# Cross-attention and feed-forward, twice, on eight cores: weights by head group, half-row first queries, 64-row head pairs for the scores

## The chip, the cores and the metric

One Trainium2 chip, all 8 of its cores. Each core runs the same program on its own rows; nothing is exchanged between cores. The metric is the device time in microseconds (us) of the slowest core, as the median of several executions.

## What is computed

```python
x = x + xattn0(layernorm(x), ctx)    # 16 heads of 32: Q = xn @ Wq.T; K, V = ctx @ Wkv.T; softmax(Q K.T * SCALE) V @ Wo.T
x = x + ffn0(layernorm(x))           # relu(xn @ W_fc.T)**2 @ W_proj.T, then 5 steps of a spiking neuron, mean of spikes
x = x + xattn1(layernorm(x), ctx)    # one head of 512, biases on q, k and v
x = x + linear(layernorm(x))         # xn @ CB.T * (SCB / 127) + bias
```

`x` is (2, 2048, 512), the context is (2, 154, 256), all in float32. A core has 512 rows of `x` (four row tiles of 128) and the 154 context rows of its batch entry. The change lies in the first attention; the other three blocks are not touched.

## The kernel before

**Precision.** A float32 matrix product on TensorE is mostly made of three products of a reduced 32-bit type (`fp32r` in the trace). Each operand is split into a rounded part `_hi`, written by ScalarE (ACT, a cast), and a remainder `_lo`, written by VectorE (DVE) for activations and by GpSimd (POOL) for weights. `split_matmul` (line 89) adds hi*hi, hi*lo and lo*hi into one PSUM bank. Context products (keys and values of the first attention) are plain float32 products of two records each.

**The opening.** SyncE's queue issues the loads in this order (lines 303 to 314): the four tiles of `x`, the context, the key weights `wk0` (512 KB), the four row slices of the query weights (256 KB each, `weights` 0 to 3), the value weights, then the weights of the output projection. VectorE takes the statistics of all four row tiles as they land, then normalises the four tiles (`norm_apply`, line 588; GpSimd makes each tile's inverse deviation, `inverse_std`, line 345). TensorE turns each tile (`transpose_rows`, line 830), ScalarE and VectorE write the turned tile as `xt_hi` and `xt_lo`. TensorE then makes all keys (lines 842 to 848), the queries of head group 0 for all 512 rows (`q_part`, line 850, four times), and the values of the first 128 context rows (`values_of_first`, line 865).

**Keys.** 16 heads make 4 groups of 4. `k_hi` and `k_lo` are [128, 4, 616]: for each group, 4 x 154 columns, of which a head's 154 columns are nonzero only in that head's 32 partitions. The two tensors are zeroed first (lines 367 and 609), and then four casts and four subtractions of 32 partitions each fill the blocks (`keys_hi`, line 461; lines 623 to 629).

**The steps.** There are 16 steps `s`: group `g = s // 4`, row tile `t = s % 4`. `scores(s)` (line 881) makes 128 x 616 scores in two PSUM banks with six products of 308 columns, 128 rows deep. VectorE takes the maxima (`maxima`), ScalarE four exponentials with their sums (`exponents`), VectorE the reciprocals, GpSimd the products (`normalise`). `scores(s)` waits for the exponentials of step `s-2`; the exponentials of `s` wait for `normalise(s-2)`. Around the scores TensorE has, by fixed tables: the query parts of the next group (`Q_PARTS`, which are cast at `QUERIES_AT`), the turning of the probabilities (`PT_AT`), and the products with the values (`PV_AT`). At steps 4 to 7 ScalarE and GpSimd also split one weight of the output projection each (`weight_hi`, `weight_lo`). Every engine runs its own list in order; nothing passes a waiting instruction on the same engine.

**After the steps** follow the output projection, the second norm, the feed-forward block (from about 95 us) and the tail (from about 175 us), whose order is written out by hand.

Lines that the steps of the prediction touch: 41 and 42 (`Q_PARTS`, `QUERIES_AT`), 303 to 316 (loads), 354 to 374 and 395 to 399 (GpSimd's list), 461 to 480 and 505 to 516 (ScalarE's), 609 to 632 and 677 to 693 (VectorE's), 838 to 879 and 881 to 894 and 969 to 986 (TensorE's).

## Time and profile before

| | |
|---|---|
| runs | 228.41 us median of 3 (228.05 to 228.50) |
| the profiled execution | 229.56 us, span of its slowest core 228.0 us |
| spans of the eight cores | 224.6 to 228.0 us |
| TensorE busy | 202.8 us (89%) |
| VectorE, ScalarE, GpSimd busy | 138.6, 90.7, 112.1 us |
| first scores | 23.22 us after the start |
| last scores (step 15) | 64.28 us |

The span runs from the first to the last instruction of one core; the profiled execution's own time is 1.56 us above it. Busy shares are averages over stages with different limits, so the stage of the change is read from the timelines.

### The profile page before, as it was taken

The numbers are of one execution on the slowest core, as the hardware profiler recorded it, in microseconds if no ns is written. First come the engines' busy times: TensorE is split into PE (matmuls) and PEld (weight loads), VectorE is DVE, ScalarE is ACT, GpSimd is POOL, SyncE is SP. The second block draws the span as 40 slices with busy tenths as digits, with TensorE's granted clock in tenths as the row PEclk, the third lists the DMA queues.
The fourth block names the chain that finished last, engine by engine and source line by source line (L and its number), as shares of the span: only waits on it lengthen the run. The fifth ranks groups of instructions, "written<-read, shape, count | busy, mean of one in ns | idle before, by whom it ended". The sixth has DMA issues, their size and how long they took to land.

```text
span 228.0 us, 3734 instructions; the slowest of 8 cores (224.6 to 228.0 us)
## 1 busy us (share of the span) xinstructions
PE 202.8 (89%) x1012; PEld 161.2 (71%) x1012; DVE 138.6 (61%) x266; ACT 90.7 (40%) x250; POOL 112.1 (49%) x132
## 2 busy tenths in 40 slices
PE   0099999697999998899999999999999997699975
PEld 0095768366765847798888888888888885697765
DVE  6467477749693419927655542235549889746762
ACT  0086588657554010456755544454440112202210
POOL 5454158935446303379877764459773001203350
PEclk9999999889999999999999999999999999855999
DMA  5998001203700300015565455520000000000013
GB/s 109 266 342 232 1 1 50 92 0 111 304 4 3 92 0 0 0 49 166 164 179 142 138 139 133 150 90 0 0 3 0 0 1 3 0 1 0 0 48 139
DMA packets 9236, 17.97 MB, mean 79 GB/s; under 512 B 1280, under 2 KB 1664, under 8 KB 9088
## 3 DMA queue, kind: packets, MB, share of 16 engines
q1 hardware_dynamic: 9216, 17.73, 27.0%
q8 instruction: 9, 0.15, 0.3%
q14 instruction: 11, 0.09, 0.1%
HBM read 16.68 MB, written 1.05 MB: 78 GB/s over the span
## 4 chain that ended last, share of the span: by engine, by line
PE 70%; DVE 13%; issue 8%; DMA 3%; ACT 3%; POOL 1%; SPq 1%; DVEq 0%; ACTq 0%; POOLq 0%
PE psum_rows L91 11%; PE psum_rows L93 11%; PE psum_rows L92 11%; PE psum_q L93 5%; PE psum_q L92 5%; PE psum_q L91 5%; PE psum_o L91 3%; PE psum_o L93 3%; PE psum_o L92 3%; DMA x_rows<-x 3%; PE psum_o L913 2%; PE psum_o L916 2%; PE psum_tr L1055 2%; DVE minus_max L645 2%; DVE stats L581 2%
## 5 line engine op out<-in xcount | busy, mean ns | idle before, releaser
L492 ACT ACTIVATE exps<-psum_rows,bias_max 128x154 f32<-128x154 f32 x64 | 24.1, 390 | 15.5 <-DVE bias_max L648 14.6
L348 POOL TENSOR_SCALAR var_eps<-mean_var 128x1 f32<-128x1 f32 x16 | 3.5, 218 | 54.0 <-DVE mean_var L586 54.0
L386 POOL TENSOR_TENSOR probs<-exps,inv_sum 128x512 f32<-128x512 f32 x16 | 16.7, 1041 | 23.5 <-DVE inv_sum L683 21.9
L343 POOL TENSOR_TENSOR fc_lo<-raw,fc_hi 128x512 fp32r<-128x512 f32 x16 | 22.0, 1383 | 9.6 <-ACT fc_hi L447 9.6
L91 PE MATMUL psum_rows<-pr_hi,h_hi 128*128 128x512 f32 x64 | 25.4, 396 | 0.0
L93 PE MATMUL psum_rows<-pr_hi,h_lo 128*128 128x512 f32 x64 | 25.0, 391 | 0.0
L92 PE MATMUL psum_rows<-pr_lo,h_hi 128*128 128x512 f32 x64 | 24.9, 389 | 0.0
L343 POOL TENSOR_TENSOR pr_lo<-raw,pr_hi 128x512 fp32r<-128x512 f32 x16 | 21.6, 1356 | 6.5 <-ACT pr_hi L447 6.5
L607 DVE TENSOR_TENSOR h_lo<-hidden_rows,h_hi 128x512 fp32r<-128x512 f32 x16 | 14.9, 934 | 13.4 <-ACT h_hi L544 13.4
L645 DVE TENSOR_REDUCE minus_max<-psum_rows 128x4 f32<-128x616 f32 x16 | 12.8, 798 | 10.2 <-PE psum_rows L93 10.2
L655 DVE COPY pt<-psum_tr 128x512 f32<-128x512 f32 (+1 forms) x20 | 13.0, 685 | 5.1 <-PE psum_tr L903 5.0
L555 ACT CAST xt_hi<-psum_tr 128x512 fp32r<-128x512 f32 x8 | 4.7, 587 | 28.0 <-PE psum_tr L1055 28.0
L835 PE MATMUL psum_tr<-ident,xn 128*128 128x128 f32 x24 | 4.4, 326 | 12.5 <-DVE xn L594 12.5
L91 PE MATMUL psum_rows<-k_hi,q_hi 128*128 128x308 f32 x32 | 11.5, 360 | 4.3 <-DVE q_lo L607 4.0
L93 PEld LDWEIGHTS psum_rows<-pr_hi,h_lo 128*128 128x128 f32 x64 | 12.0, 188 | 2.8
L748 DVE SCALAR_TENSOR_TENSOR hidden_rows<-psum_o,hidden_rows 128x512 f32<-128x512 f32 x8 | 5.5, 690 | 13.9 <-ACT hidden_rows L538 13.9
L544 ACT CAST h_hi<-hidden_rows 128x512 fp32r<-128x512 f32 x16 | 9.9, 621 | 9.9 <-DVE hidden_rows L748 9.9
L92 PEld LDWEIGHTS psum_rows<-pr_lo,h_hi 128*128 128x128 f32 x64 | 12.0, 188 | 2.6
L91 PE MATMUL psum_o<-xt_hi,fc_hi 128*128 128x512 f32 (+1 forms) x36 | 13.5, 374 | 0.4 <-DVE hidden_rows L748 0.4
L91 PEld LDWEIGHTS psum_rows<-pr_hi,h_hi 128*128 128x128 f32 x64 | 12.0, 188 | 2.5
L91 PE MATMUL psum_q<-xt_hi,fc_hi 128*128 128x512 f32 (+1 forms) x36 | 13.3, 370 | 0.0
L93 PE MATMUL psum_q<-xt_hi,fc_lo 128*128 128x512 f32 (+1 forms) x36 | 13.3, 370 | 0.0
(160 smaller groups left out, 560.5 us busy)
## 6 DMA issues: line engine op xcount, KB each, us to landing
raw<-weights SPq DMA_DIRECT2D x44, 256.0 KB, 2.8
x_rows<-x SPq DMA_DIRECT2D x4, 256.0 KB, 4.2
wk_sb<-wk SPq DMA_DIRECT2D x2, 512.0 KB, 7.1
wv_sb<-wv SPq DMA_DIRECT2D x2, 512.0 KB, 8.0
wq_sb<-wq SPq DMA_DIRECT2D x1, 1024.0 KB, 10.3
out<-x_rows SPq DMA_DIRECT2D x3, 256.0 KB, 3.4
bv_rows<-bv SPq DMA_DIRECT2D x1, 256.0 KB, 10.0
scb_rows<-scb SPq DMA_DIRECT2D x1, 256.0 KB, 5.3
```

The costliest lines, as they stand in the source:

```text
L91: nc.tensor.matmul(out, stat[0], mov[0], start=start, stop=False)
L92: nc.tensor.matmul(out, stat[0], mov[1], start=False, stop=False)
L93: return nc.tensor.matmul(out, stat[1], mov[0], start=False, stop=stop)
L343: nc.gpsimd.tensor_tensor(lo, raw[:, j % RAW_RING], hi.bitcast(F32), ALU.subtract).then_inc(w_lo_done, 1)
L386: nc.gpsimd.tensor_tensor(first, tile[:, :, 0:P], scale.to_broadcast([P, GH, P]), ALU.mult)
L492: ins = nc.scalar.activation(exps[:, s % 2, h * CTX:(h + 1) * CTX], score_slot(s)[:, h // 2, (h % 2) * CTX:(h % 2 + 1) * CTX], ACT.Exp, bi ...
L544: nc.scalar.copy(h_hi[:, f % HELD], hidden_rows[:, f % 3]).then_inc(h_hi_done, 1)
L555: nc.scalar.copy(to, view(psum_turn[n])).then_inc(turn_hi_done[n], 1)
L607: nc.vector.tensor_tensor(to, source, hi.bitcast(F32), ALU.subtract).then_inc(done, 1)
L645: nc.vector.tensor_reduce(minus_max[:, s], score_slot(s).rearrange("p a (h c) -> p a h c", h=2), AX_X, ALU.max, negate=True).then_inc(max_ ...
L655: nc.vector.tensor_copy(pt[0:SIZE[b], (NB * g + b) % PT_RING], bank(turn)[0:SIZE[b]]).then_inc(tr_done, 1)
L748: nc.vector.scalar_tensor_tensor(out=hidden_rows[:, f % 3], in0=psum_fc[f % 2][:], scalar=0.0, in1=hidden_rows[:, f % 3], op0=ALU.max, op1 ...
```

## The change

1. **Loads.** The query weights come by head group: load `j` (0 to 3) takes the 128 columns of group `j` from all four row slices, in pieces of 512 bytes. The first stands right behind `x`, ahead of the context. `wk0` comes in two parts (group 0, then the others), then query weights 1, the value weights, query weights 2 and 3.
2. **Start of the engines.** GpSimd sets `ones` first; TensorE then runs 12 products of 128 x 128 on it, whose result nobody reads, and 2 more after each of the first two turned tiles. ScalarE runs one exponential on a 128 x 1 tile at the start. The two zeroings of the key tensors go.
3. **Norm.** VectorE normalises a tile as soon as the next tile's statistics are done.
4. **First queries in two row halves.** Rows 0 to 255 need only tiles 0 and 1; their product goes to one bank, that of rows 256 to 511 to another, after the scores of step 0.
5. **Keys** of group 0 first; those of groups 1 to 3 after the scores of step 1. The values of the first context rows come after the scores of step 2.
6. **Key layout.** `k_hi` and `k_lo` are [128, 4, 2, 154]: block `two` holds the keys of the heads of that parity, and zeros in the other heads' partitions, by a multiplication with a head mask while PSUM is read. A score product takes 64 partitions (two heads) and 308 columns; the two halves alternate and go to two banks.
7. **Tables.** Group 1's query parts run in steps 1 to 3 (steps 0 to 2 before); query weights 2 and 3 are split at steps 2 and 4, those of the output projection at steps 5 to 8.

```diff
-Q_PARTS = ((0,), (1, 2), (3,), ())
-QUERIES_AT = [2, 3, 3] + [None] * DRAIN
+HALF = ROWS // 2
+Q_PARTS = [((), (0,), (1, 2), (3,))] + [((0,), (1, 2), (3,), ())] * (NG - 2)
+QUERIES_AT = [3, 3, 3] + [None] * DRAIN
+WEIGHTS_AT = {2: 2, 4: 3, 5: 4, 6: 5, 7: 6, 8: 7}
...
-        k_hi, k_lo = pair("k0", [P, NG, GC], early)
+        k_hi, k_lo = pair("k0", [P, NG, 2, CTX], early)
...
+    def first_queries(half):
+        return (psum_q, psum_o)[half][:, 0:HALF]
+    def key_groups(part):
+        return range(0, 1) if part == 0 else range(1, NG)
+    def key_bank(part):
+        n = len(key_groups(part))
+        return (psum_rows[:, 0] if part == 0 else psum_tr[:, 1])[:, 0:n * CTX]
...
-            sp.dma_start(raw[:, j % RAW_RING], dram["weights"][j]).then_inc(raw_loaded[j % RAW_RING], 16)
+            to, source = raw[:, j % RAW_RING], dram["weights"][j]
+            if j < KT:
+                to = to.rearrange("p (k c) -> p k c", k=KT)
+                source = dram["weights"][0:KT, :, j * P:(j + 1) * P].rearrange("k p c -> p k c")
+            sp.dma_start(to, source).then_inc(raw_loaded[j % RAW_RING], 16)
 
         for t in range(T):
             sp.dma_start(x_rows[:, t], x_view[t]).then_inc(x_loaded[t], 16)
+        load_weight(0)
         sp.dma_start(ctx_sb[:], dram["ctx_t"]).then_inc(ctx_loaded, 16)
-        sp.dma_start(wk0[:], dram["wk0"]).then_inc(wk0_loaded, 16)
-        for j in range(KT):
-            load_weight(j)
+        for part in range(2):
+            groups = key_groups(part)
+            cols = slice(groups.start * P, groups.stop * P)
+            sp.dma_start(wk0[:, :, cols], dram["wk0"][:, :, cols]).then_inc(wk0_loaded[part], 16)
+        load_weight(1)
         sp.dma_start(wv0[:], dram["wv0"]).then_inc(wv0_loaded, 16)
-        for j in range(KT, RAW_RING):
+        for j in range(2, RAW_RING):
             load_weight(j)
...
-        nc.gpsimd.memset(k_hi[:].bitcast(F32), 0.0).then_inc(k_hi_zeroed, 1)
         for t in range(T):
             inverse_std("a", t)
+        weight_lo(0)
+        weight_lo(1)
         pool.wait_ge(ctx_loaded, 16)
         nc.gpsimd.tensor_copy(ctx_rest[:], ctx_sb[:, :, P:CTX].unsqueeze(2).to_broadcast([P, KC, GH, REST])
                               ).then_inc(rest_copied, 1)
-        for j in range(KT):
-            weight_lo(j)
...
-            if 4 <= s < 4 + NG:
-                weight_lo(KT + s - 4)
+            if s in WEIGHTS_AT:
+                weight_lo(WEIGHTS_AT[s])
...
+        def keys_hi(part):
+            act.wait_ge(k_filled, part + 1)
+            if part == 0:
+                act.wait_ge(mask_step, GH + 1)
+            for two in range(2):
+                nc.scalar.activation(keys_of(k_hi, part)[:, :, two], key_bank(part).rearrange("p (g n) -> p g n", n=CTX),
+                                     ACT.Copy, scale=head_mask[:, two:two + 1]).then_inc(k_hi_done, 1)
+        def first_queries_hi(half):
+            product_hi(q_filled, half + 1, q_hi[:, 0, half * HALF:(half + 1) * HALF], first_queries(half), q_hi_done)
+        act.wait_ge(table_in_set, 1)
+        nc.scalar.activation(table_in[:], table_in[:], ACT.Exp)
         rows_hi(("a", 0), 0)
         weight_hi(0)
         rows_hi(("a", 1), 1)
+        keys_hi(0)
+        rows_hi(("a", 2), 2)
+        first_queries_hi(0)
+        rows_hi(("a", 3), 3)
         weight_hi(1)
-        rows_hi(("a", 2), 2)
-        rows_hi(("a", 3), 3)
-        for n in range(2, KT):
-            weight_hi(n)
-        for h in range(GH):
-            keys_hi(h)
-        product_hi(q_filled, 1, q_hi[:, 0], psum_q[:], q_hi_done)
...
+            if s == 0:
+                first_queries_hi(1)
+            if s == 1:
+                keys_hi(1)
+            if s == 3:
                 values_copy()
-            if 4 <= s < 4 + NG:
-                weight_hi(KT + s - 4)
+            if s in WEIGHTS_AT:
+                weight_hi(WEIGHTS_AT[s])
...
+        def keys_lo(part):
+            for two in range(2):
+                dve.wait_ge(k_hi_done, 2 * part + 2)
+                nc.vector.scalar_tensor_tensor(out=keys_of(k_lo, part)[:, :, two],
+                                               in0=key_bank(part).rearrange("p (g n) -> p g n", n=CTX),
+                                               scalar=head_mask[:, two:two + 1],
+                                               in1=keys_of(k_hi, part)[:, :, two].bitcast(F32),
+                                               op0=ALU.mult, op1=ALU.subtract).then_inc(k_lo_done, 1)
+        def first_queries_lo(half):
+            cols = slice(half * HALF, (half + 1) * HALF)
+            product_lo(q_hi_done, half + 1, q_lo[:, 0, cols], first_queries(half), q_hi[:, 0, cols], q_lo_done)
+        dve.wait_ge(consts_set, 6)
+        nc.vector.tensor_copy(ones_r[:], ones[:]).then_inc(ones_ready, 1)
+        nc.vector.memset(head_mask[:], 0.0).then_inc(mask_step, 1)
+        dve.wait_ge(mask_step, 1)
+        for h in range(GH):
+            nc.vector.memset(head_mask[h * HD:(h + 1) * HD, h % 2:h % 2 + 1], 1.0).then_inc(mask_step, 1)
+        first_stats(0)
+        norm_moments("a", 0)
+        first_stats(1)
+        norm_moments("a", 1)
         norm_apply("a", 0)
+        first_stats(2)
+        norm_moments("a", 2)
         norm_apply("a", 1)
+        first_stats(3)
+        norm_moments("a", 3)
         norm_apply("a", 2)
+        rows_lo(("a", 0), 0)
+        rows_lo(("a", 1), 1)
         norm_apply("a", 3)
+        keys_lo(0)
+        rows_lo(("a", 2), 2)
+        first_queries_lo(0)
+        rows_lo(("a", 3), 3)
...
+            if s == 0:
+                first_queries_lo(1)
+            if s == 2:
+                keys_lo(1)
...
+        def warm(n):
+            for _ in range(n):
+                nc.tensor.matmul(psum_o[:, 0:P], ones[:], ones[:], start=True, stop=True)
+        def keys(part):
+            pe.wait_ge(ctx_loaded, 16)
+            pe.wait_ge(wk0_loaded[part], 16)
+            for i, g in enumerate(key_groups(part)):
+                for k in range(KC):
+                    mm = nc.tensor.matmul(key_bank(part)[:, i * CTX:(i + 1) * CTX], wk0[:, k, g * P:(g + 1) * P], ctx_sb[:, k],
+                                          start=(k == 0), stop=(k == KC - 1))
+            mm.then_inc(k_filled, 1)
...
+        def first_product(half, passes):
+            cols = slice(half * HALF, (half + 1) * HALF)
+            if passes[0] == 0:
+                pe.wait_ge(tr_done, 2 * (half + 1))
+                pe.wait_ge(w_hi_done, 1)
+            if 2 in passes:
+                weight_ready(pe, "wq", 0)
+            for k in range(KT):
+                for i in passes:
+                    w, x = ((wq_hi, xt_hi), (wq_hi, xt_lo), (wq_lo, xt_hi))[i]
+                    mm = nc.tensor.matmul(first_queries(half), w[:, 0, k * P:(k + 1) * P], x[:, k, cols],
+                                          start=(k == 0 and i == 0), stop=(k == KT - 1 and i == 2))
+            if passes[-1] == 2:
+                mm.then_inc(q_filled, 1)
...
+        pe.wait_ge(ones_set, 1)
+        warm(12)
+        pe.wait_ge(consts_set, 6)
+        transpose_rows("a", 0)
+        warm(2)
+        transpose_rows("a", 1)
+        warm(2)
+        transpose_rows("a", 2)
+        keys(0)
+        first_product(0, (0, 1))
+        first_product(0, (2,))
+        transpose_rows("a", 3)
+            pe.wait_ge(q_lo_done, 2)
...
-            if t == 0:
-                pe.wait_ge(q_lo_done, g + 1)
-            if s == 0:
-                pe.wait_ge(k_lo_done, GH)
+            if s in (0, 2):
+                pe.wait_ge(q_lo_done, s // 2 + 1)
+            elif t == 0:
+                pe.wait_ge(q_lo_done, g + 2)
+            if s in (0, T):
+                pe.wait_ge(k_lo_done, 2 * (s // T + 1))
             if s >= 2:
                 pe.wait_ge(exp_done, s - 1)
             rows = slice(t * P, (t + 1) * P)
-            for two in range(2):
-                keys = slice(two * 2 * CTX, (two + 1) * 2 * CTX)
-                mm = split_matmul(nc, score_slot(s)[:, two], (q_hi[:, g % 2, rows], q_lo[:, g % 2, rows]),
-                                  (k_hi[:, g, keys], k_lo[:, g, keys]), True, True)
+            for step, (q, k) in enumerate(((q_hi, k_hi), (q_hi, k_lo), (q_lo, k_hi))):
+                for two in range(2):
+                    half = slice(two * P // 2, (two + 1) * P // 2)
+                    mm = nc.tensor.matmul(score_slot(s)[:, two], q[half, g % 2, rows], k[half, g].rearrange("p a n -> p (a n)"),
+                                          start=(step == 0), stop=(step == 2))
...
+            if s == 0:
+                first_product(1, (0, 1, 2))
+            if s == 1:
+                keys(1)
+            if s == 2:
+                values_of_first()
             if g < NG - 1:
-                for k in Q_PARTS[t]:
+                for k in Q_PARTS[g][t]:
```

## Rows read from the trace of the kernel before

**Rows 1.** Page: the span.

```profile
span 228.0 us, 3734 instructions; the slowest of 8 cores (224.6 to 228.0 us)
...
```

**Rows 2.** Chain of waits, 0 to 72: start us, us, what.

```profile
...
14.76 3.05 PE psum_rows L846 x16
...
22.27 0.70 DVE q_lo L607
...
23.22 0.38 PE psum_rows L91
23.59 0.14 PE psum_rows L92
...
24.30 0.23 PE psum_q L91
...
29.95 1.72 PE psum_tr L875 x4
...
44.48 1.87 PE psum_o L913 x8
...
60.04 1.05 PE psum_q L941 x8
61.09 0.45 PE psum_tr L903 x4
...
```

**Rows 3.** VectorE's timeline: start us, us, what, count, [idle before, releaser].

```profile
...
4.19 1.28 DVE L581 BATCH_NORM_STATS2 stats<-x_rows 128x6 f32<-128x512 f32 x2 [0.42 <-DMA x_rows<-x]
...
7.40 0.69 DVE L581 BATCH_NORM_STATS2 stats<-x_rows 128x6 f32<-128x512 f32 x1 [1.84 <-DMA x_rows<-x]
...
9.31 0.69 DVE L581 BATCH_NORM_STATS2 stats<-x_rows 128x6 f32<-128x512 f32 x1 [1.13 <-DMA x_rows<-x]
...
10.21 1.00 DVE L594 TENSOR_SCALAR xn<-x_rows,mean_var,rstd 128x512 f32<-128x512 f32 x2
...
```

**Rows 4.** TensorE's timeline, 0 to 46.

```profile
...
10.90 1.94 PE L835 MATMUL psum_tr<-ident,xn 128*128 128x128 f32 x8 [10.90 <-DVE xn L594]
...
31.48 0.38 PE L91 MATMUL psum_rows<-k_hi,q_hi 128*128 128x308 f32 x1
...
42.47 0.38 PE L91 MATMUL psum_rows<-k_hi,q_hi 128*128 128x308 f32 x1 [1.96 <-DVE q_lo L607]
...
```

**Rows 5.** ScalarE's timeline, opening and step 4.

```profile
...
12.07 1.28 ACT L451 ACT_TABLE_LOAD   x1 [12.07 <-PE psum_tr L835]
...
14.85 0.63 ACT L447 CAST wq_hi<-raw 128x512 fp32r<-128x512 f32 x1
...
33.89 0.39 ACT L492 ACTIVATE exps<-psum_rows,bias_max 128x154 f32<-128x154 f32 x1 [0.58 <-DVE bias_max L648]
...
```

**Rows 6.** Issues on SyncE's queue: start us, us, what.

```profile
...
2.92 0.43 SPq L305 DMA_DIRECT2D ctx_sb<-ctx_t  x1
3.40 0.43 SPq L306 DMA_DIRECT2D wk_sb<-wk  x1
...
```

**Rows 7.** The same loads: count, KB each, us from issue to landing.

```profile
...
wk_sb<-wk SPq DMA_DIRECT2D x1, 512.0 KB, 8.4
...
ctx_sb<-ctx_t SPq DMA_DIRECT2D x1, 154.0 KB, 6.7
...
```

**Rows 8.** GpSimd's timeline, step 4.

```profile
...
36.14 1.29 POOL L343 TENSOR_TENSOR wo_lo<-raw,wo_hi 128x512 fp32r<-128x512 f32 x1 [0.77 <-ACT wo_hi L447]
...
```

**Rows 9.** Windows of 1 us: PE, PEld, DVE, ACT, POOL busy, granted clock, DMA share.

```profile
...
44.00:45.00 1.00, 1.00 (x6) 0.20 (x8) 0.89 (x2) 0.00 (x0) 1.00 (x1) 0.50 0.57 197
...
```

**Rows 10.** TensorE's timeline around the value products of group 1.

```profile
...
56.78 0.30 PE L93 MATMUL psum_rows<-k_hi,q_lo 128*128 128x308 f32 x1
57.08 1.07 PE L913 MATMUL psum_o<-pt,v_sb 128*32 128x512 f32 x8
...
```

**Rows 11.** Their weight loads: ns min/median/max, first and last start us.

```profile
...
L913 PEld LDWEIGHTS psum_o<-pt,v_sb x8: 106/106/109, 57.0 to 57.1; 128*32 128x32 f32 x8
...
```

**Rows 12.** Weight loads for scores by form: busy us, mean ns.

```profile
...
L92 PEld LDWEIGHTS psum_rows<-k_lo,q_hi 128*128 128x128 f32 x32 | 6.1, 189 | 0.5 <-issue 0.5
...
```

More of the change, by code:

```diff
@@ L175, in cross_attention_ffn_twice @@
     with ExitStack() as early:
-        k_hi, k_lo = pair("k0", [P, NG, GC], early)
+        k_hi, k_lo = pair("k0", [P, NG, 2, CTX], early)
+        q_hi, q_lo = pair("q", [P, 2, ROWS], early)
         v_sb = sb("v_sb", [P, D], F32, early)
         v_rest = sb("v_rest", [P, D], F32, early)
-        q_hi, q_lo = pair("q", [P, 2, ROWS], early)
         exps = sb("exps", [P, 2, GC], F32, early)
@@ L291, in tile_of_keys, with keys_of @@
         return slice(b * P, b * P + SIZE[b])
+    def keys_of(k, part):
+        groups = key_groups(part)
+        return k[:, groups.start:groups.stop]
     block = ctx.enter_context(nc.Block())
@@ L836, in transpose_rows @@
             mm.then_inc(tr_filled, 1)
-        pe.wait_ge(consts_set, 7)
-        for t in range(T):
-            transpose_rows("a", t)
-        pe.wait_ge(ctx_loaded, 16)
-        pe.wait_ge(wk0_loaded, 16)
-        for g in range(NG):
-            for k in range(KC):
-                mm = nc.tensor.matmul(psum_rows[:, g // 2, (g % 2) * CTX:(g % 2 + 1) * CTX],
-                                      wk0[:, k, g * P:(g + 1) * P], ctx_sb[:, k], start=(k == 0), stop=(k == KC - 1))
-        mm.then_inc(k_filled, 1)
@@ L935, in keys1 @@
                 pe.wait_ge(wk1_loaded, 16)
-                pe.wait_ge(q_lo_done, NG)
+                pe.wait_ge(q_lo_done, NG + 1)
             else:
```

62 lines of the change are left out of this document (19 added, 43 removed).

## Prediction

> **What bounds the kernel now.** I read four views in this order. The page gives the span, 228.0 us [rows 1]; the profiled execution took 229.56 us, 1.56 more, and the median of the runs is 228.41. Sums are made against the profiled execution and moved to the median by subtraction. The chain of waits says what the first 72 us hang on [rows 2]: tile 3 of `x`, the turned tiles, all keys, the keys' casts, the remainder of the queries, and only at 23.22 the first scores. The timelines show what each engine did meanwhile. VectorE had both first tiles by 4.19 and measured them in 1.28 us, yet normalised tile 0 at 10.21, as the statistics of tiles 2 (landed 7.40) and 3 (9.31) stand ahead in its list [rows 3]. TensorE began at 10.90 and took 1.94 us for 8 turns; the chain shows 4 turns in 0.45 later on, and 16 key records in 3.05 us against 8 in 1.05 later [rows 4, 2]. So the opening runs at about half pace until some 16 us: the lower of the clock's two levels (1.2 and 2.4 GHz), though no lower clock is recorded there. ScalarE loads its table at 12.07, for 1.28 us, with turned tiles waiting [rows 5]. From the first scores on TensorE is nearly always busy: step 0 at 23.22, step 4 at 31.48 [rows 2, 4], 8.26 us, of which scores are 4 x 0.87, four query parts 4 x 3 x 0.233 = 2.8 and the rests' values 1.72. Later it stalls 1.96 us ahead of step 8 for the queries of group 2 [rows 4], and behind that stall the clock is at 0.50 (1.2 GHz) in the window 44 to 45 [rows 9]; the value products then take 1.87 where they took 1.07 later [rows 2, 10]. A saving in this stage passes on to the end: what follows waits for the last step's results, and the feed-forward block shows no idle TensorE.
>
> **The change, part by part.**
>
> *Loads.* Context and key weights were issued at 2.92 and 3.40 and landed 6.7 and 8.4 us later, at 9.6 and 11.8 [rows 6, 7]. Query weights 0 (256 KB) now stand in front. What is queued up to the first key part is 1,562 KB (1,024 + 256 + 154 + 128), against 1,690 KB for x, context and all keys before. So the first query weights land between 9.6 and 11 (take 10.3) and the first keys by 11.8. The 512-byte pieces are dearer per byte by a factor that no row gives: bounds 0 and +1.5 us (a doubling of the 384 KB at the 1,690 KB in 8.9 us that 2.92 to 11.8 shows), I take 0, as the byte count has 0.7 us in hand. No other order on SyncE's queue matters: query weights 1 are wanted near 16, values near 21.
>
> *Norm and turns.* Tile 0 can be normalised 1.4 us of GpSimd and semaphores after 4.9, so its turn runs near 7; tile 1 comes behind tile 2's statistics, 7.40 + 0.69, and turns near 8.8; tile 2 behind tile 3's, near 10.7. The zeroings that go, the head mask and the early table load lie before 4.19 and cost or give nothing there; the table load leaves ScalarE's path, but that path no longer begins with it.
>
> *First half product.* ScalarE: query weights at 10.3, cast 0.63 [rows 5]; tile 1's cast 0.6, to 11.5; VectorE's remainder 0.70, to 12.3. GpSimd's weight remainder 1.29 [rows 8], to 12.3. Keys of group 0 (4 records x 0.13) from 11.8. The product is 12 matmuls of 256 columns, near half of 0.233 [rows 2], 1.46 us in all: 12.4 to 13.9 at the full clock. ScalarE's two masked key casts and VectorE's two remainders (154 columns, 0.3 to 0.4 each) end near 14.2, tile 2's remainder at 14.8, the queries' half remainder (0.4) at 15.2, and with the 0.24 us that the chain shows before a score, step 0 begins at 15.4. At the lower clock keys and product cost 2.0 us more, of which 0.5 hides under VectorE: 16.9. TensorE is warmed by 12 products (24 records of 0.1 to 0.2 us, until 4 to 6.5 us, so in no tile's way), but is then less than half busy from 7 to 12. The stall of 1.96 us before step 8 was followed by the lower clock, too [rows 4, 9]. I take the middle, 16.1: **7.1 us earlier** (bounds 15.4, and 18.4 with the dear pieces).
>
> *Moved behind step 0, now on TensorE's path*: the second half product 1.46, twelve key records 12 x 0.131 = 1.57, the first rows' values 1.72. Sum 4.75, all paid, since TensorE goes without a gap from step 0 to step 4: 8.26 + 4.75 = 13.0. Nothing else needs that long there. VectorE has 4 x 1.1 (maxima, reciprocals) + 0.4 + 1.3 (masked keys of three groups) + 0.7 + 0.7 = 7.5. ScalarE 4 x 1.5 (four exponentials of 0.39 [rows 5]) + 0.4 + 1.1 + 0.5 + 0.6 + 0.5 = 9.1. VectorE's wait for the second query half (queued behind it: the maxima of step 1) ends near 20, ahead of step 2; group 1's queries are ready under the rests' values. Step 4: 16.1 + 13.0 = 29.1, **2.4 us earlier** than 31.48.
>
> *Steps 4 to 8* hang on GpSimd: 1.29 us for a weight [rows 8] and about as much for a normalisation, in turn, and on the casts between. The change leaves steps 4 to 7 one weight each and adds one at step 8 and one at step 2, where GpSimd has idle time. The stall before step 8 remains; the gain passes through unchanged. Later group tables are the same.
>
> *64-row pairs.* Score matmuls follow each other by 0.143 us [rows 2], so six take 0.86. No row shows a 64-row product. Nearest are the value products, four 32-column tiles of the array: 8 records in 1.07 us [rows 10], where four one after another would take 8 x 0.43 = 3.4, and their 8 weight loads all start within 0.1 us [rows 11]. So tiles overlap, loads included. But the last full-array matmul starts at 56.78 and the first tiled one at 57.08, 0.16 us later than the pitch of 0.14: a gap at entry, and I take the same at leaving.
> By the overlap: 3 x 0.143 + 2 x 0.16 = 0.75, a gain of 0.11 a step. Bounds: no gaps, 0.43, a gain of 0.43; no overlap and both gaps, 1.18, a loss of 0.32. If only weight loads were serial ((189 - 106) / 96 columns = 0.86 ns a column [rows 11, 12], 0.11 each), 0.66 + 0.32 = 0.98, a loss of 0.12. I take 0.11, as the nearest row overlaps loads too. It counts in the 12 steps in which TensorE sets the pace (0 to 3, 8 to 15): 12 x 0.11 = **1.3**.
> The Trainium skill, TensorEngine Tiling (Array Packing), Key Properties, speaks against this part: a change of tiling mode drains the engine, while tiles of one mode load and multiply in parallel. By that rule the trace agrees at the entry gap of 0.16 us; taken with the two gaps and full overlap it gives the 0.75 above, taken without overlap the 1.18.
>
> **Sum**: 2.4 + 1.3 = 3.7. The profiled time becomes 229.56 - 3.7 = 225.9; the median 228.41 - 3.7 = **224.7**.
>
> **The rivals.**
> *A. Forecast*: opening earlier, three moved products paid back, pairs slightly cheaper. 0.56. Its own range is 223.0 to 226.4 (the clock in the opening, +-0.8; pairs between the loss of 0.12 and a gain of 0.2, -2.7 to +1.1 us round the 1.3).
> *B. Pairs run without gaps, or the stall before step 8 shrinks.* For it: that stall ends in a cast queued behind exponentials, and the scores ahead of it get shorter; against it: GpSimd sets the rhythm there. Gapless pairs give 12 x 0.43 = 5.2 in place of 1.3: 220.8. A vanished clock dip gives about 1.3 (0.8 on the value products and 0.5 on the next): 223.4. Together with chance 0.16, around 221.5.
> *C. The opening waits for loads.* If 512-byte pieces cost double, or the clock stays low, step 0 begins at 18.4 and step 4 at 31.4: only the pairs' 1.3 is left, 227.1. Against it: fewer bytes are ahead. 0.14.
> *D. Slower: the pairs do not overlap.* Place: every `scores(s)`. Six matmuls at the old pitch and two gaps make 1.18 against 0.86; over 12 steps +3.8, with the gain of 2.4 from the opening: 229.8. It decides from 1.07 us for the six and their gaps on (0.86 + 2.4 / 12). For it: two weight loads stand ahead of each pair; and no row shows row tiles. Against it: rows 10 and 11. 0.14.
> That the change does not do what it says cannot be more than part of these: the masked keys and lists are plain in the diff.
>
> **How the numbers follow.** Likeliest is A, 224.7. The range takes in A whole, most of B and C: 221.3 to 228.0; left out are D and the far end of B, about 0.18. A measurement of this kernel can tell some 0.2% (0.46 us) from no change. Faster by more: A, B and most of C, 0.84. Within: the edge between C and D, 0.03. Slower: D with a late opening at its side, 0.13.
>
> **What the changed profile would show.** Right, step by step: the first scores start at 15.4 to 17; step 4's at 28.5 to 30; TensorE has no idle between; a step's six score matmuls start as three pairs within about 0.45 us, with a gap of some 0.16 before the first and behind the last; step 8 comes after a stall of about 2 us on the queries' remainder, at 39 to 40.5. Wrong: `keys` or the first half product wait for a load beyond 13; the clock is low through steps 0 to 4; scores in a single file at 0.14 us; step 15 not over 2 us ahead of 64.28 - then the rows behind it say which rival took the gain.

## The result

The kernel takes **227.96 us** in the median of 20 runs (226.63 to 230.73), against 228.64 (228.05 to 229.34) for the kernel before beside it: ratio 0.9964, 95% interval 0.9952 to 0.9975. It is faster by 0.7 to 0.8 us, where 3.7 was forecast. Executions over 1.5% above the fastest of their kernel, or with one die (four of the cores) at a lower clock, are left out of the comparisons below: the changed kernel's median without its two is 227.89 us, and of e1 to e4, where one die was so every time, only the other die's four cores are compared. The profiled execution took 227.93 us. Page of the changed kernel: the span, and the granted clock in 40 slices.

```profile
span 226.4 us, 3844 instructions; the slowest of 8 cores (222.7 to 226.4 us)
...
PEclk9999999599999999999999999999999999555999
```

Chain of waits of the changed kernel, 0 to 30 (start us, us, what); it answers to [rows 2, 4]:

```profile
3.93 7.38 DMA wk_sb<-wk
...
11.45 0.78 PE psum_rows L906 x4
...
14.32 0.43 DVE q_lo L643
...
14.98 0.69 PE psum_rows L978 x6
...
15.93 1.65 PE psum_o L921 x12
17.58 0.62 PE psum_rows L978 x6
18.20 1.77 PE psum_tr L906 x12
...
21.30 1.92 PE psum_o L954 x4
...
28.50 0.70 PE psum_rows L978 x6
...
29.30 0.81 DVE minus_max L699
```

The opening did what it should, and better: step 0 at 14.98 (before 23.22), with the first keys' weights landed at 11.31 as the last load that counts. What was moved stands behind it on TensorE: 1.65 + 1.77 + 1.92 = 5.3 us. Step 4 is at 28.50, before 31.48, and TensorE waits ahead of it, which it did not before (TensorE's timeline of the changed kernel):

```profile
28.50 0.41 PE L978 MATMUL psum_rows<-k_hi,q_hi 64*128 64x308 f32 x2 [0.68 <-DVE q_lo L643]
```

This wait, for the remainder of group 1's queries, is 0.4 to 0.7 us on all eight cores. Then comes the stall ahead of step 8. TensorE's timeline of the changed kernel (start us, us, what, count, [idle before, releaser]):

```profile
39.10 0.63 PE L978 MATMUL psum_rows<-k_hi,q_hi 64*128 64x308 f32 x2 [2.01 <-DVE q_lo L643]
39.49 0.49 PE L978 MATMUL psum_rows<-k_lo,q_hi 64*128 64x308 f32 x2
...
41.75 1.94 PE L999 MATMUL psum_o<-pt,v_sb 128*32 128x512 f32 x8
43.62 2.08 PE L1002 MATMUL psum_o<-pt,v_rest 104*128 104x512 f32 x2
45.62 0.46 PE L978 MATMUL psum_rows<-k_hi,q_hi 64*128 64x308 f32 x2
```

Step 8 is at 39.10, still 3.4 us ahead of 42.47 [rows 4]. But on this core the clock is at 0.50 (1.2 GHz) from 38.9 to 45.8, 6.8 us, where the profiled core of before had 3.4 us of it around [rows 9]. Steps 8 to 9 take 6.5 us; before they took 4.8. A second stall, 1.20 us ahead of step 12, is followed by a low clock on three cores (0, 1 and 3). The slowest core of an execution sets the time, so the cores have to be seen side by side. Spans by core, changed kernel:

```profile
core: us from the first to the last instruction, mean granted TensorE clock
...
core 2: 222.7 us, clock 0.968
core 3: 223.8 us, clock 0.962
...
core 5: 226.4 us, clock 0.947
...
core 7: 226.2 us, clock 0.947
```

The span follows the clock: core 2 had no low stretch before the tail, cores 5 and 7 had a double one. The stall ahead of step 8 is 2.0 us on every core, but the clock fell behind it on five of the eight only. Before, no core was below 0.954. The starts of score steps below come from the timelines of all cores, as means over the eight ("output" is the first product of the attention's output, "last" that of the last linear; f1 to f3 are explained below):

```
               step 0  step 4  step 8  step 9  step 12  step 15  output    last     end
before          21.87   30.13   41.12   45.55    54.23    62.53   69.51  223.19  226.08
changed         14.86   28.32   38.91   43.81    51.95    60.82   67.99  221.34  224.64
f1 before,full  22.00   30.30   41.34   44.61    53.28    61.59   68.57  217.99  220.90
f2 changed,full 14.84   28.28   38.88   42.45    50.75    59.02   66.23  215.52  218.94
f3 rows,full    16.22   29.50   40.51   43.78    52.47    60.77   67.79  217.01  219.96
```

Averaged over all cores and runs the change is worth 1.2 us (225.7 to 224.6); of the slowest core's gain 0.7 is left, as the low stretches lie unevenly.

### The profile page after: what moved, and what is told of

Its sections match the earlier page's. It is cut to its first block, busy times and chain, and to the rows that moved or that the text cites. A ratio compares the mean times of both kernels' runs of the same rounds, so it can differ in the third digit from the quotient of the medians.

```text
span 226.4 us, 3844 instructions; the slowest of 8 cores (222.7 to 226.4 us)
## 1 busy us (share of the span) xinstructions
PE 207.4 (92%) x1056; PEld 160.6 (71%) x1056; DVE 136.8 (60%) x271; ACT 90.1 (40%) x252; POOL 109.8 (48%) x132
## 4 chain that ended last, share of the span: by engine, by line
PE 71%; DVE 11%; issue 8%; DMA 3%; ACT 3%; POOL 1%; SPq 1%; DVEq 0%; ACTq 0%; POOLq 0%
PE psum_rows L93 10%; PE psum_rows L94 10%; PE psum_rows L95 10%; PE psum_q L93 6%; PE psum_q L95 5%; PE psum_q L94 5%; PE psum_o L93 4%; PE psum_o L95 3%; PE psum_o L94 3%; DMA wk_sb<-wk 3%; PE psum_rows L978 3%; PE psum_o L1002 2%; PE psum_o L999 2%; PE psum_tr L989 2%; PE psum_tr L1147 2%
## 5 line engine op out<-in xcount | busy, mean ns | idle before, releaser
L643 DVE TENSOR_TENSOR h_lo<-hidden_rows,h_hi 128x512 fp32r<-128x512 f32 x16 | 14.6, 912 | 13.7 <-ACT h_hi L580 13.7
L93 PE MATMUL psum_o<-xt_hi,fc_hi 128*128 128x512 f32 (+1 forms) x36 | 13.5, 375 | 0.4 <-DVE hidden_rows L806 0.4
L94 PE MATMUL psum_q<-xt_lo,fc_hi 128*128 128x512 f32 (+1 forms) x36 | 13.3, 371 | 0.0
L95 PE MATMUL psum_o<-xt_hi,fc_lo 128*128 128x512 f32 (+1 forms) x36 | 13.3, 370 | 0.0
```

Of the source, the lines that this page charges most:

```text
L93: nc.tensor.matmul(out, stat[0], mov[0], start=start, stop=False)
L94: nc.tensor.matmul(out, stat[0], mov[1], start=False, stop=False)
L95: return nc.tensor.matmul(out, stat[1], mov[0], start=False, stop=stop)
L643: nc.vector.tensor_tensor(to, source, hi.bitcast(F32), ALU.subtract).then_inc(done, 1)
```

## The experiments

Each ran beside the kernel before on the same chip. Where a number of "cores' mean" stands, it is the span averaged over the eight cores and over all compared runs of that kernel. All kernels compute the whole block; unread products are extra.

**a1: the order of the halves.**

```diff
-            for step, (q, k) in enumerate(((q_hi, k_hi), (q_hi, k_lo), (q_lo, k_hi))):
-                for two in range(2):
+            for two in range(2):
+                for step, (q, k) in enumerate(((q_hi, k_hi), (q_hi, k_lo), (q_lo, k_hi))):
```

> The changed kernel with one edit: the six 64-row score products run half 0 first, then half 1, in place of alternating. Overlap theory: two products of one row half cannot overlap, so a step's scores take 6 x 0.14 = 0.86 us between the same gaps, 0.43 more than in the changed kernel (0.57 from the first pair's start to the third's end); where TensorE sets the pace (steps 0 to 3 and 8 to 11) that is up to 8 x 0.43 = 3.4 us, and the time is 1.5 to 3.5 us above the changed kernel's. Rival, that other engines set the pace in the steps: under 0.5 us above it.

Measured 227.05 us, ratio 0.9942 (0.9919 to 0.9965): no slower. This was meant to take the overlap away and didn't. TensorE's timeline of a1, one step and the query product behind it:

```profile
33.34 0.41 PE L978 MATMUL psum_rows<-k_hi,q_hi 64*128 64x308 f32 x2
33.59 0.31 PE L978 MATMUL psum_rows<-k_lo,q_hi 64*128 64x308 f32 x2
33.73 0.30 PE L978 MATMUL psum_rows<-k_hi,q_lo 64*128 64x308 f32 x2
33.97 0.50 PE L93 MATMUL psum_q<-xt_hi,wq_hi 128*128 128x512 f32 x1
```

Six products still take 0.63 us, and the two of a kind are recorded together. So the halves overlap in either order; my expectation of a single file was wrong.

**a2: whole rows.** Keys and scores as before the change (128-row products over zeroed keys), all else changed.

```diff
-            for two in range(2):
-                nc.scalar.activation(keys_of(k_hi, part)[:, :, two], ..., scale=head_mask[:, two:two + 1])
+            for h in range(GH):
+                nc.scalar.copy(keys_of(k_hi, part)[rows, :, h * CTX:(h + 1) * CTX], ...)
-                    mm = nc.tensor.matmul(score_slot(s)[:, two], q[half, g % 2, rows], ...)
+                mm = split_matmul(nc, score_slot(s)[:, two], (q_hi[:, g % 2, rows], q_lo[:, g % 2, rows]), ...)
```

> The changed kernel with the 128-row keys and scores of before (zeroed key tensors, four 32-partition casts and remainders per key part). Theory that the pairs' gaps (0.1 before and 0.1 behind in the profile) eat their overlap and that VectorE sets the pace from step 12: the time is within 0.7 us of the changed kernel's, steps 12 to 15 are alike. Rival, that the pairs bring the 1.3 us that I forecast: 1.3 us above the changed kernel, and step 9 to step 12 0.4 us longer.

Measured 226.78 us, ratio 0.9923 (0.9905 to 0.9941): **1.1 us less than the changed kernel**, which neither expectation had, although step 0 is 1.5 us later (16.36 in the mean). Seven of its eight cores have a stretch at 0.50 at 8 to 13 us, where TensorE has little to do, and none at 38 to 57. The pairs can't be judged while the clock varies with them.

**a3 and b2: the stalls before steps 8 and 12 filled** with 8 and 4 unread products, in the changed kernel and in the kernel before.

```diff
+            if s == T + 3:
+                pe.wait_ge(v_copied, 1)
+                warm(8)
+            if s == 2 * T + 3:
+                pe.wait_ge(o_lo_done, 1)
+                warm(4)
```

> The changed kernel with products that nobody reads in the two stalls of TensorE ahead of steps 8 and 12 (8 and 4 of them, some 1.7 and 0.85 us). They take no time from the work, they only keep TensorE active. Clock theory: the stretches at 0.50 between 38 and 57 us go on all or most cores; the slowest core, which has two of them in the changed kernel (6.8 us), gains 1.5 to 3 us. Rival, that the lower clock is no cause of the lost gain (the chains of the other engines would take up the time): under 0.5 us below the changed kernel, dips or none.

> The kernel before with products that nobody reads in its two stalls ahead of steps 8 and 12 (8 and 4 of them). In its trace six of eight cores have one stretch of 3.4 us at 0.50 behind step 8, and that step is 4.8 us long there against 3.3 on the two others. Clock theory: the stretch goes on all cores; those six gain 1.5 us, the time falls by 1.0 to 1.8. Rival, that the low clock is only the change's trouble: under 0.4 us.

a3: 225.09 us, ratio 0.9839 (0.9823 to 0.9855), **2.8 us below the changed kernel**, with no low clock between 38 and 57 us on any core. b2: 227.76 us, ratio 0.9963 (0.9942 to 0.9985), 0.9 below the kernel before, a little less than expected. TensorE's timeline of a3, to be read against the one above:

```profile
36.75 1.95 PE L899 MATMUL psum_o<-ones 128*128 128x128 f32 x16
38.92 0.41 PE L978 MATMUL psum_rows<-k_hi,q_hi 64*128 64x308 f32 x2 [0.22 <-DVE q_lo L643]
...
40.43 1.06 PE L999 MATMUL psum_o<-pt,v_sb 128*32 128x512 f32 x8
41.43 1.13 PE L1002 MATMUL psum_o<-pt,v_rest 104*128 104x512 f32 x2
42.48 0.41 PE L978 MATMUL psum_rows<-k_hi,q_hi 64*128 64x308 f32 x2
```

The scores start no earlier (the wait for q_lo is the same work of VectorE), but the values take 1.06 and 1.13 instead of 1.94 and 2.08, and step 9 comes 3.57 us behind step 8 instead of 6.5. Filled like this, the change is worth 227.76 - 225.09 = 2.7 us.

**a4: the second and third queries one step earlier**, `QUERIES_AT = [3, 2, 2]` for `[3, 3, 3]`.

> The changed kernel with the queries of groups 2 and 3 cast one step earlier (at steps 6 and 10, ahead of the exponentials, in place of 7 and 11). Stall theory: the 2.0 us stall before step 8 and the 1.2 us one before step 12 come from the cast's place in ScalarE's list; step 8 starts about 1.5 us earlier, and with the stall the stretch at 0.50 behind it goes too on most cores: together 2 to 3.5 us below the changed kernel. Rival, that GpSimd's list sets the rhythm of steps 4 to 8 anyway: under 0.7 us, with the wait now on the exponentials.

Measured 226.75 us, ratio 0.9902 (0.9878 to 0.9927), 1.1 below the changed kernel, where 2 to 3.5 were expected. Step 8 came 1.5 earlier (37.40), without a low clock; but step 9 came 4.79 behind it, as the value products between them waited 1.16 us for VectorE's copies of the turned probabilities. The stall moves one step on.

**c1: a cold opening**, without the 16 unread products (`warm(12)`, `warm(2)` twice).

> The changed kernel without its 16 unread products in the opening (12 at the start, 2 behind each of two turns). Theory that they bring the full clock to the first half product (its 12 matmuls are 0.118 us apart in the changed kernel): the turns, keys and first product run at half pace, step 0 starts 1 to 2 us later, step 4 as well, and the time rises by 0.5 to 2 us, if the stretches at 0.50 after step 8 stay as they are. Rival: step 0 waits on the other engines and moves by under 0.5 us.

Measured 228.99 us, ratio 1.0012 (0.9993 to 1.0031), 1.1 above the changed kernel: without them the change would be no gain. Step 0 is 0.8 later (15.64), and four cores meet the low clock at 53 to 61, two of them twice as long; in the changed kernel it is three, each once.

**c2: whole rows (a2) with the stalls filled.**

> The run with full rows (a2) with the two stalls filled as in a3. With no stretch at 0.50 in either, this against a3 gives the worth of the pairs and their key layout alone. Theory: the pairs by themselves give -0.4 us in steps 4 to 8 and again in 9 to 12, and cost 0.2 in steps 0 to 4, 0.3 in step 8 and 0.2 behind step 15; the rest of the difference is in the key casts ahead of step 0 (1.5 us earlier with the masks). So 1.0 to 1.7 us above a3. Rival, that the pairs are worth nothing with a steady clock: within 0.4 us of a3.

Measured 226.29 us, ratio 0.9897 (0.9875 to 0.9918), 1.2 above a3, as expected: with no low clock behind the stalls in either, a2's lead is gone. The 1.2 isn't the pairs' worth alone, though. All eight cores of c2 have a stretch at 0.50 between 7.7 and 13.5 us, in the opening, where a3 has none.

**c3: VectorE's program moved by eight instructions**, on top of a3.

```diff
+        for i in range(8):
+            nc.vector.memset(spare[:, i:i + 1], 0.0)
         first_stats(0)
```

> The run with filled stalls (a3) with eight 1-column memsets more at the start of VectorE's list, ahead of the first statistics. In the changed kernel VectorE starts its last sum 0.40 us after TensorE's last product, in the kernel before 0.04. Theory that this is VectorE waiting for its own instructions, at a place that depends only on how many instructions stand before it: with eight more the 0.4 us leaves the end (from the last product to the end 2.9 in place of 3.3 us) and turns up elsewhere; 0 to 0.5 us below a3. Rival, a cost of the changed kernel's data or banks: the end stays at 3.3 us.

Measured 223.88 us, ratio 0.9796 (0.9771 to 0.9820), 1.2 below a3, more than I expected. The chains of waits show one of the places. The end of the changed kernel:

```profile
223.30 0.13 PE psum_q L95
...
223.48 0.40 issue
223.88 0.42 DVE x_rows L871
```

and the end of f4, which has the same eight instructions:

```profile
215.49 0.13 PE psum_q L95
...
215.67 0.04 issue
215.71 0.42 DVE x_rows L873
```

VectorE's last sum starts 0.40 us late in the first, with everything it needs in place, and at once in the second. From the last product to the end all eight cores take 3.3 us, in the kernel before and in c3 2.9 to 3.0; from step 15 to the attention's output it is 7.17, 6.98 and 6.82.

**e1, e2, g2, g1: what the shift is.** The eight writes alone in the changed kernel (e1) and in the kernel before (e2, g2); and their 32 bytes a partition without the writes, in the filled kernel f2 (g1). For e1 to e4 the mean span of four cores is given (225.90 for the kernel before there).

> The changed kernel with nothing added but eight writes of one column each at VectorE's start, so that every later instruction of VectorE stands eight places further on. Theory 1 (part of VectorE's time is spent waiting for its own instructions at fixed places of its program): the last product of the last linear to the end of the span shrinks from 3.3 to 2.9-3.0 us on all cores, the steps 12 to 15 and the drain keep or lose a few tenths, and the kernel comes out 0.5 to 1.2 us below the changed one (median 226.7 to 227.5). Theory 2 (the 1.2 us that the same eight writes were worth beside filled stalls came from something else, the granted clock of that run above all): the time stays within 0.3 us of 227.9, with the stretches at 0.50 at steps 8 and 12 as before.

> The kernel before with the same eight writes of one column at VectorE's start. Theory 1 (position in the program decides): the kernel before has 2.9 us from the last product to the end already, so there is nothing to win there, and the shift moves other waits at random: between -0.5 and +0.6 us of the kernel before, the gap at the end 2.9 or 3.3. Theory 2 (eight more instructions help any kernel): 0.5 to 1.2 us below the kernel before.

> The filled changed kernel (f2) with the 32 bytes a partition of the spare tile set aside but none of the eight writes. Theory 1 (what counts is where VectorE's instructions stand): nothing changes, mean span 218.5 to 219.1, step 15 to the first product of the attention's output 7.2 us and the last product to the end 3.35 us as in f2. Theory 2 (what counts is that every later tile moved by 32 bytes): 217.3 to 217.9, with 6.8 and 3.0 us there, as in the kernel with the writes (f4).

> The kernel before with the eight writes, again, for a time against its own kernel before on another chip. Theory 1 (position decides, and each kernel has its own unlucky places): the step 15 to the attention's output 7.36 instead of 6.98 us and 2.9 at the end as it was, so 0 to 0.5 slower than before, unless the first linear again takes 65.8 instead of 67.1 us, which is then the shift's doing and makes it 0.8 to 1.2 us faster. Theory 2 (the 65.8 us belonged to the chip of that run): 67.1 us there, and the kernel the same as before or up to 0.5 slower.

e1: 223.49, thus 2.4 below the kernel before, where the unshifted one is 1.2 below: the shift is worth 1.2 whatever the clock. e2: 224.82, 1.1 below the kernel before; g2, on another chip, 227.63 us, ratio 0.9953 (0.9937 to 0.9970), 1.1 again. My expectation that there is nothing to win in the kernel before was wrong. In it the shift costs 0.38 us between step 15 and the output (7.36 instead of 6.98) and changes nothing at the end, but the feed-forward block's first linear takes 66.0 us from its first product to its last instead of 67.3, on both chips: its products of 512 columns follow each other by 0.227 us instead of 0.233, which no wait in the trace explains. g1: 220.51 us, cores' mean 218.5 against 218.8 for f2, with 7.18 us to the output (7.20 in f2) and 3.6 at the end (3.4). So it is the place of the instructions, not that of the tiles.

**e3, f4: the tail filled too.** On top of c3, nine unread products around the scores, values and turned probabilities of the second attention (the expectations call it the pooler's heads); f4 is the same kernel on another chip.

```diff
-           ..., ("scores", 1), ("turn_c", 2), ("values", 0), ("turn_p", 1),
-           ("scores", 2), ...
+           ..., ("scores", 1), ("warm", 3), ("turn_c", 2), ("values", 0), ("warm", 2), ("turn_p", 1),
+           ("warm", 4), ("scores", 2), ...
```

> The changed kernel with filled stalls before steps 8 and 12, the eight writes at VectorE's start, and nine unread products of 128 columns in the pooler's heads (three behind the scores, two behind the values, four behind the turned p of the second part). Theory 1 (the 13.7 to 17.1 us at a granted clock of 0.50 between 190 and 210 us follow the short waits between the small products there): with the waits filled, at least one stretch of 3.4 us at 0.50 goes on most cores, and the time falls 0.5 to 2 us below 223.9. Theory 2 (the low clock there follows the linears' own waits for weights or the norm, which are not filled): the stretches stay 13.7 to 17.1 us long and the time stays within 0.4 us of 223.9, or rises by up to 0.5 as nine products of 0.1 us stand in the chain.

> The fastest kernel so far (stalls and tail filled, VectorE's program moved by eight instructions), this time beside its neighbours on one chip. Theory 1 (the shift is worth 1.1 us whatever the clock): 1.0 to 1.3 us below the filled changed kernel without the shift, mean span of an undisturbed die 217.3 to 217.7, median near 219.5 where no die is disturbed. Theory 2 (the shift mattered only where the clock fell): within 0.4 us of it.

e3: 217.46, 4.3 below c3 (221.7, on another chip), more than twice what I expected. f4: **220.02 us, ratio 0.9596 (0.9574 to 0.9617)**: 9.1 us below the kernel before, the fastest of all. Windows of the changed kernel in the tail (start:end, us; busy and count of PE, PEld, DVE, ACT, POOL; granted clock; DMA):

```profile
190.00:192.00 2.00, 1.00 (x5) 0.35 (x3) 2.00 (x7) 0.85 (x3) 0.00 (x0) 1.00 0.00 0
192.00:194.00 2.00, 1.58 (x8) 1.61 (x9) 1.89 (x5) 0.00 (x0) 0.64 (x2) 0.63 0.00 0
194.00:196.00 2.00, 2.00 (x12) 2.00 (x12) 1.08 (x5) 0.00 (x0) 0.13 (x1) 0.50 0.00 0
```

and the same windows of e3:

```profile
190.00:192.00 2.00, 2.00 (x13) 1.69 (x13) 2.00 (x9) 0.58 (x1) 0.00 (x0) 1.00 0.00 0
192.00:194.00 2.00, 1.97 (x16) 1.74 (x14) 2.00 (x7) 0.85 (x3) 0.00 (x0) 1.00 0.00 0
194.00:196.00 2.00, 1.95 (x16) 1.65 (x15) 1.90 (x6) 0.00 (x0) 0.77 (x2) 1.00 0.00 0
```

With TensorE half idle at 190 to 192 the clock falls, and stays at 0.50 for 13.7 or 17.1 us on every core, through work that fills the engine. With nine products of no use the fall doesn't come there. The kernel before has the same loss at the same place, so this gain isn't the change's.

**e4: earlier queries (a4), shifted**, with two and three unread products before steps 8 and 12.

> The changed kernel with the second and third head group's queries taken one step earlier, two and three unread products before steps 8 and 12, and the eight writes at VectorE's start. Theory 1 (the wait before step 8 is the queries' low halves; taken earlier it goes, but the same VectorE work then delays the turned probabilities of step 8): step 8 starts 1.5 us earlier than in the changed kernel, step 9 no more than 0.3 earlier than with filled stalls alone, and the time is 223.3 to 224.5, about that of the filled and shifted kernel (223.9). Theory 2 (earlier queries are a gain by themselves): 222.3 to 223.3.

221.56, c3's figure elsewhere being 221.7: about the same, as theory 1 had it, though step 8 came 1.0 us earlier (37.89) and not 1.5.

**f1, f2, f3: the change at a full clock.** Both fillings, no shift: in the kernel before (f1), the changed kernel (f2), and the changed kernel with whole rows (f3).

> The kernel before with twelve unread products before steps 8 and 12 and nine in the pooler's heads: nothing else changed. Meant to have no stretch at a granted clock of 0.50 on any core, so that it stands against the changed kernel filled in the same way. Theory 1 (the filled tail is worth as much here as in the changed kernel, 4.2 us in a core's span between the filled and shifted kernel and the tail-filled one): mean span of an undisturbed die 220.5 to 221.5, 4 to 5 us below the kernel before (225.9). Theory 2 (part of the low clock has another source): over 223.

> The changed kernel with the same twelve and nine unread products and no shift of VectorE's program. Theory 1 (the change by itself, at a full clock throughout, is worth what the milestones up to the last step say: 7 us of opening, less 4.75 moved behind step 0, less or plus some tenths of score products and VectorE's waits): mean span 218.3 to 219.0 on an undisturbed die, 2.0 to 2.7 us below the kernel before filled likewise. Theory 2 (my forecast's sum of 3.7 holds once the clock is full): 3.5 to 4 us below it.

> The changed kernel with scores of whole 128-row products over zeroed keys as before, in place of the 64-row pairs, and the same 21 unread products. It tells the pairs' worth at a full clock: by the milestones s0 is 1.5 us later (its keys wait for more of ScalarE and VectorE) and no more than 0.4 of it is made good by the steps. Theory 1 (the pairs bring the earlier first step and nothing in the steps themselves): 0.9 to 1.5 us above the filled changed kernel, all of it there by step 4. Theory 2 (the pairs bring 1.3 us in the 16 steps, as forecast): 2.3 to 3 us above it.

```
    median us (lowest, highest)   ratio to before (95%)     cores' mean   mean clock
f1  223.56 (223.11, 223.83)       0.9752 (0.9731, 0.9772)   220.82        0.997
f2  221.14 (220.27, 222.16)       0.9652 (0.9627, 0.9678)   218.79        0.996
f3  222.56 (221.96, 222.65)       0.9705 (0.9683, 0.9727)   220.04        0.989
f4  220.02 (219.27, 220.48)       0.9596 (0.9574, 0.9617)   217.56        0.996
```

This is the cleanest measurement: the change by itself is worth 223.56 - 221.14 = **2.4 us** (2.0 in the cores' mean), and the pairs with their key layout 1.25 in the mean. But f3's clock is lower, 0.989: five of its eight profiled cores have 3.4 us at 0.50 in the opening, between 7.9 and 13.2 us, and one of f2's has. Cores whose mean clock in a run was 0.999 or more average 220.58 (f1, 23 of them), 218.60 (f2, 18) and 219.26 (f3, 7): the change 2.0, and the pairs with their layout 0.7. The table of steps says where. Against whole rows (f3 against f2), they bring 1.38 at step 0 (1.2 between the cores without a low clock in the opening, 15.89 against 14.71), as fewer casts stand before it, 1.22 at step 4, 1.75 at step 15 and 1.02 at the end. TensorE's timeline, from one set of turned probabilities over the scores into two query products. f2, pairs:

```profile
44.63 0.60 PE L989 MATMUL psum_tr<-ident,probs 128*128 128x128 f32 x4
45.16 0.41 PE L978 MATMUL psum_rows<-k_hi,q_hi 64*128 64x308 f32 x2
45.40 0.31 PE L978 MATMUL psum_rows<-k_lo,q_hi 64*128 64x308 f32 x2
45.55 0.30 PE L978 MATMUL psum_rows<-k_hi,q_lo 64*128 64x308 f32 x2
45.78 0.50 PE L93 MATMUL psum_q<-xt_hi,wq_hi 128*128 128x512 f32 x1
46.11 0.40 PE L94 MATMUL psum_q<-xt_lo,wq_hi 128*128 128x512 f32 x1
```

f3, whole rows:

```profile
46.29 0.60 PE L988 MATMUL psum_tr<-ident,probs 128*128 128x128 f32 x4
46.65 0.39 PE L93 MATMUL psum_rows<-k_hi,q_hi 128*128 128x308 f32 x1
...
47.44 0.31 PE L95 MATMUL psum_rows<-k_hi,q_lo 128*128 128x308 f32 x1
47.58 0.40 PE L93 MATMUL psum_q<-xt_hi,wq_hi 128*128 128x512 f32 x1
47.81 0.40 PE L94 MATMUL psum_q<-xt_lo,wq_hi 128*128 128x512 f32 x1
```

From the scores to the first query product it is 0.62 us against 0.93. But the scores start 0.53 behind the turns against 0.36, and the second query product 0.33 behind the first against 0.23. From turns to second product: 1.48 against 1.52, a gain of 0.04.

## Why the prediction was wrong

Its likeliest case (A) held in kind, its sum of 3.7 did not; the rivals B, C and D didn't happen. The measured 227.96 lies at the upper edge of the range (228.0), and inside it by luck: it is outside A's own range (223.0 to 226.4), in the part that was there for late loads. A's range was also narrower than its terms, which reach 224.7 + 0.8 + 2.7 = 228.2. By its steps:

- *Loads.* First query weights were predicted at 10.3 and the cast of them began at 8.94; first keys by 11.8, landed 11.31. The 512-byte pieces cost nothing that shows. (Their bound of +1.5 doesn't come out of its figures: 384 KB at 190 KB a us are 2.0.)
- *Step 0* 7.1 earlier: 7.0 in the mean of the cores (7.16 at a full clock). That this fits is luck, as two errors cancel: step 0 came 1.2 earlier than 16.1 (14.86 in the mean), and the 23.22 it was taken from was 1.35 late. The 16.1 is off in part because the half product ran at full pace: its 256-column matmuls start 0.12 us apart at 12.64 to 12.99. c1 shows what the unread products give (0.8).
- *Moved behind step 0*: 4.75 predicted, 5.3 in the chain and 5.2 from the cores' mean (13.46 against 8.26 from step 0 to 4). Term too small by 0.45. In f3, with whole rows and no wait over 0.12 us ahead of step 4, it is 13.28, so 5.0 are the products and 0.2 came with the pairs: the prediction had TensorE go without a gap and the queries ready, but their remainder is 0.4 to 0.7 late. Step 4 came 1.8 to 2.0 earlier in the mean, not 2.4. On the profiled cores it is 3.0, only because the core chosen in the trace of before was a late one: its step 0 at 23.22 where eight cores average 21.87, and its execution's 229.56 lies above the 20 runs made beside the changed kernel. Working from one core was a fault of method.
- *Steps 4 to 8* kept the stall, as predicted (2.01 us for 1.96), but the gain did not pass unchanged: they take 10.59 us in the mean, before 10.99. The chain to step 8 goes through VectorE's maxima of step 4, which start 0.80 us behind the first score product (28.50 to 29.30) with pairs and 1.19 with whole rows (31.48 [rows 4] to 32.67), nearly the same on all eight cores. Chain of waits of the kernel before:

```profile
32.67 0.81 DVE minus_max L645
```

- *64-row pairs*, 0.11 a step and 1.3 in all: the step that was mis-sized. I had the overlap and the two gaps, but took the gap at leaving as 0.16 from the entry and left out that the first pair's pitch is longer (0.24). With the switches included a step gains 0.04 between other products, steps 4 to 15 gain 0.55 with all else that changed there (f1 to f2), and steps 12 to 15 nothing (8.27 against 8.31), as VectorE's maxima and copies stand in the chain there. Against whole rows (f3 to f2) steps 0 to 4 take 0.16 longer, for the wait ahead of step 4; 4 to 8 take 0.41 less, 8 to 12 0.09 and 12 to 15 0.03: 0.37 where 1.3 was forecast, nearly all of it in the four steps that were left out of the 12. What did pay, 1.2 to 1.4 us ahead of step 0, is the masked key layout that comes with the pairs, which I had counted to the opening. The Trainium skill, TensorEngine Tiling (Array Packing), Key Properties, says that a change of tiling mode drains the engine; the trace agrees, 0.17 us at entering and 0.10 at leaving.
- *"A saving in this stage passes on to the end"*: this step failed. 2.57 us at step 15 at a full clock were 1.96 at the end. 0.23 went before the output, 0.5 behind the last product, both places where VectorE's start shifts with the position of its instructions (c3, e1, g1).
- *The clock* after the stall before step 8: the prediction saw it [rows 4, 9], had it in rival B as something that could vanish, and never as something that could get longer. It did. At a full clock the change is worth 2.4 to 2.7 us (f1 to f2 with the tail filled too, b2 to a3 with the stalls alone), as it stands 0.7 to 0.8: **the low clock takes 1.6 to 2.0 us** of the slowest core's gain, and 0.8 to 1.2 of the cores' mean. For the slowest core that is the greatest part of what is missing; a3 shows that it comes with the two stalls, as no core there has a low clock behind them.

In the mean: 3.7 forecast, less 0.4 at step 4, 0.75 in the steps and 0.6 behind them is 2.0 (measured 2.03); less 0.8 for the clock is 1.2; and 0.7 in the slowest of eight cores.

What stays open: why the low clock came behind some stalls and not others, and twice as long on cores 5 and 7, with stalls of 2.0 us on every core; and by what the eight instructions speed up the first linear in the kernel before.

## What to carry to other kernels

A stall of TensorE costs twice when its clock falls behind it: look at the granted clock on every core before pricing a saved microsecond, and fill stalls of 1 to 2 us with unread products before judging other edits. Here twelve plus nine such products are worth 5.6 us in the old kernel and 6.8 in the new, more than the restructuring itself. Price a tiled product between its neighbours, switches included, not by its own pitch. And with eight cores take starts as means over all of them: one core's trace was 1.35 us off at step 0.

## What the runs showed of the hardware

- TensorE idle for 2.0 us ahead of step 8 was followed by 3.4 to 6.8 us at 0.50 on five of eight cores, and TensorE half idle from 190 to 192 us, in the tail, by 13.7 to 17.1 us on every core, through stretches in which the engine was full. The Trainium skill, TensorE: Matmul & The Clock Gate, HAM oscillation, describes a kernel that falls back to the lower clock at each of TensorE's waits for a load. These traces agree that the fall comes behind a wait (6.5 against 3.57 us for step 8 to 9), but not behind each.
- Products on the two 64-row halves start together even when one half's three all stand before the other's (a1), six in 0.63 us.
- Eight writes on VectorE that nobody reads, ahead of everything else, are worth 1.1 to 1.2 us in both kernels, at different places. The Trainium skill, Runtime: NRT & Kernel Launch, Instruction fetch mechanics, has engines refill their instructions in blocks and calls the cost mostly hidden. The 0.40 us at the end, gone with the shift, isn't hidden; that it is such a refill, no run here shows.
